# Causal attention: the corner mask of the first pass moves from TensorE products to a VectorE operation

## What was changed

The first pass of stage c issues no mask products. Its corner blocks are handled by one VectorE operation that adds a bf16 table (zeros for the first keys, the mask for the last 128), writes the sum back to the same bank and gives the row maximum. The other blocks keep the plain maximum. The table is set once, at the start of the stage. The second pass is as before.

```diff
-        blocks = sb("blocks", [3, 4, P], BF16) if causal else None
+        blocks = sb("blocks", [2, 4, P], BF16) if causal else None
+        corner_mask = sb("corner_mask", [BANK], BF16) if causal else None
...
                     q.wait_ge(emptied[n], use - 1)
-                    if corner:
-                        q.wait_ge(sem["blocks_cast"], 1)
-                    for m in range(4 if corner else 0):
-                        for twin in range(heads_at_once):
-                            part = slice(ROWS * (head + twin), ROWS * (head + twin + 1))
-                            e.matmul(banks[n + twin][:, wide - P + ROWS * m:wide], blocks[part, 0, m, :],
-                                     blocks[part, 1, m, ROWS * m:P], start=m == 0, stop=False,
-                                     skip_group_check=True, tile_position=(part.start, 0))
                     for twin in range(heads_at_once):
                         part = slice(ROWS * (head + twin), ROWS * (head + twin + 1))
                         made = e.matmul(banks[n + twin][:, 0:wide], q1[i % 2][part, P * t:P * (t + 1)],
-                                        kt[i % 3][part, BANK * c:hi], start=not corner, stop=True,
-                                        skip_group_check=corner, tile_position=(part.start, 0))
+                                        kt[i % 3][part, BANK * c:hi], start=True, stop=True,
+                                        tile_position=(part.start, 0))
                     made.then_inc(filled[n], 1)
...
                     if causal:
                         q.wait_ge(sem["dma_blocks"], 16)
-                        e.tensor_copy(blocks[:, :, :, :].rearrange("p n m q -> p (n m q)"),
-                                      blocks_f).then_inc(sem["blocks_cast"], 1)
+                        for n_block, source in enumerate((0, 2)):
+                            made = e.tensor_copy(blocks[:, n_block, :, :].rearrange("p m q -> p (m q)"),
+                                                 blocks_f[:, 4 * P * source:4 * P * (source + 1)])
+                            made.then_inc(*((sem["blocks_cast"], 1) if n_block else chain.step()))
+                        q.wait_ge(chip.constants_cast, 2)
+                        e.memset(corner_mask[:, 0:BANK - P], 0.0).then_inc(sem["corner_set"], 1)
+                        e.tensor_copy(corner_mask[:, BANK - P:BANK], chip.masks[:, 0:P]).then_inc(sem["corner_set"], 1)
...
                     q.wait_ge(filled[n], use)
-                    e.tensor_reduce(top2[i % 2][:, t, c, head:head + heads_at_once],
-                                    chip.psum[:, n:n + heads_at_once, 0:wide], AX.X, ALU.max).then_inc(emptied[n], 1)
+                    if causal and BANK * c + wide == widths[t]:
+                        q.wait_ge(sem["corner_set"], 2)
+                        made = e.tensor_tensor_reduce(banks[n][:, 0:wide], banks[n][:, 0:wide], corner_mask[:, BANK - wide:BANK],
+                                                      1.0, MASKED, ALU.add, ALU.max, top2[i % 2][:, t, c, head:head + 1])
+                    else:
+                        made = e.tensor_reduce(top2[i % 2][:, t, c, head:head + heads_at_once],
+                                               chip.psum[:, n:n + heads_at_once, 0:wide], AX.X, ALU.max)
+                    made.then_inc(emptied[n], 1)
```

More of the change, by code:

```diff
@@ L394, in mha_stage @@
     sem = chip.semaphores(name, "dma_weights dma_bias cleared top_cleared normed rotated biased zeroed k_split q_split "
-                                "v_copied rounded topped raised shifted valued finished dma_blocks blocks_cast")
+                                "v_copied rounded topped raised shifted valued finished dma_blocks blocks_cast "
+                                "corner_set")
     with ExitStack() as scope:
@@ L535, in tensor_ @@
                     wide = hi - BANK * c
-                    corner = causal and hi == widths[t]
                     for source in (("turn_k", i, c), ("turn_q1", i, t // TPB)):
@@ L565, in tensor_ @@
                             e.matmul(banks[n][:, lo:lo + ROWS * (m + 1)], blocks[rows_of, 0, m, :],
-                                     blocks[rows_of, 2, m, 0:ROWS * (m + 1)], start=m == 3, stop=False,
+                                     blocks[rows_of, 1, m, 0:ROWS * (m + 1)], start=m == 3, stop=False,
                                      skip_group_check=True, tile_position=(ROWS * g, 0))
```

## The computation

```python
def _L1_attn_ref(x, W_Q, W_K, W_V, W_O):
    NUM_HEADS, D_K = 16, 8
    ...
    Q, K, V = (proj(W_Q), proj(W_K), proj(W_V))
    cos, sin = _rope_tables(S, D_K)
    Q = _apply_rope(Q, cos, sin)
    K = _apply_rope(K, cos, sin)
    scores = jnp.einsum('bhsd,bhtd->bhst', Q, K) / jnp.sqrt(jnp.float32(D_K))
    causal = jnp.tril(jnp.ones((S, S), dtype=bool))
    scores = jnp.where(causal[None, None], scores, -jnp.inf)
    attn = jax.nn.softmax(scores, axis=-1)
    out = jnp.einsum('bhst,bhtd->bhsd', attn, V)
    out = out.transpose(0, 2, 1, 3).reshape(B, S, D_MODEL)
    return jnp.einsum('bsd,ed->bse', out, W_O)
```

## Baseline

| | |
|---|---|
| median of 3 runs | 5018.72 us (5011.31 to 5023.57) |
| the profiled execution: time, span | 5018.88 us, 5017.5 us |
| TensorE (PE) busy over the span | 4665.0 us, 93% |
| VectorE (DVE) busy | 4324.5 us, 86% |
| ScalarE (ACT) busy | 3291.3 us, 66% |
| GpSimd (POOL) busy | 2930.2 us, 58% |
| first and last maximum of stage c (L731) | start at 3851.6 and 4399.7 us |

### Its profile

One profiled execution on the slowest core, in us unless ns is written; L12 is line 12 of the kernel. 1 busy time (PEld: TensorE's weight loads), 2 busy tenths in 40 slices (PEclk: granted clock), 3 DMA queues, 4 the chain that ended last, 5 costly groups with the idle time before them and its releaser, 6 DMA issues.

```text
span 5017.5 us, 149633 instructions
## 1 busy us (share of the span) xinstructions
PE 4665.0 (93%) x62728; PEld 3234.6 (64%) x62728; DVE 4324.5 (86%) x8627; ACT 3291.3 (66%) x6490; POOL 2930.2 (58%) x3101
## 2 busy tenths in 40 slices
PE   6999997999999999999999999999996999989978
PEld 3444444777777777777777777777775555545467
DVE  7989997999999999999999999999986777768566
ACT  4888884666666666666666666666663777756632
POOL 1330305778877887788778777877872222016744
PEclk7999998999999999999999999999997999989989
DMA  0000100000000000000000000000000000000000
GB/s 25 2 2 1 34 6 25 23 10 12 13 27 11 12 13 27 10 13 14 26 13 16 13 27 11 12 13 10 8 5 27 2 2 2 2 17 1 1 1 18
DMA packets 51764, 63.72 MB, mean 13 GB/s; under 512 B 12820, under 2 KB 41258, under 8 KB 50322
## 3 DMA queue, kind: packets, MB, share of 16 engines
q1 hardware_dynamic: 51090, 54.14, 3.6%
HBM read 25.17 MB, written 4.19 MB: 6 GB/s over the span
## 4 chain that ended last, share of the span: by engine, by line
PE 54%; DVE 26%; ACT 9%; issue 8%; POOL 3%; DMA 0%; SPq 0%; DVEq 0%; POOLq 0%; ACTq 0%
PE psum L582 7%; PE psum L1182 6%; PE psum L1244 6%; PE psum L551 5%; PE psum L1227 4%; PE psum L1259 3%; DVE a_top L731 3%; PE psum L1191 3%; PE psum L1299 3%; DVE b_cross L1498 3%; DVE b_stat L1537 3%; PE psum L568 2%; DVE x L1531 2%; DVE x L1494 2%; DVE b_prob_t L1550 1%
## 5 line engine op out<-in xcount | busy, mean ns | idle before, releaser
L1651 POOL TENSOR_TENSOR x<-x,b_cross 128x512 f32<-128x512 f32 x768 | 984.4, 1285 | 58.3 <-DVE b_cross L1498 58.3
L1657 POOL TENSOR_TENSOR x<-x,b_norm 128x512 f32<-128x512 f32 x768 | 788.3, 1046 | 206.9 <-ACT b_norm L1338 206.0
L1259 PE MATMUL psum<-b_w_vo,b_mixed 128*128 128x128 f32 x6144 | 779.1, 275 | 0.3 <-issue 0.3
L1259 PEld LDWEIGHTS psum<-b_w_vo,b_mixed 128*128 128x128 f32 x6144 | 753.4, 192 | 26.8 <-issue 0.4
L731 DVE TENSOR_REDUCE a_top<-psum 128x2 f32<-128x1024 f32 x512 | 604.1, 1218 | 64.8 <-PE psum L551 61.1
L665 ACT ACTIVATE a_prob<-psum 128x512 f32<-128x512 f32 x1024 | 543.3, 598 | 60.1 <-PE psum L568 46.3
L1664 POOL TENSOR_TENSOR x<-x,b_stat 128x512 f32<-128x512 f32 x384 | 397.5, 1048 | 309.4 <-DVE b_stat L1542 309.0
L1331 ACT ACTIVATE b_square<-psum 128x512 f32<-128x512 f32 x768 | 462.6, 602 | 143.8 <-PE psum L1182 120.7
L1494 DVE TENSOR_TENSOR x<-psum,b_table 128x512 f32<-128x512 f32 x768 | 515.6, 671 | 16.3 <-ACT b_square L1331 15.6
L1380 ACT COPY b_mixed<-psum 128x512 f32<-128x512 f32 x768 | 439.6, 601 | 137.1 <-PE psum L1244 137.0
L1498 DVE TENSOR_TENSOR b_cross<-psum,b_table 128x512 f32<-128x512 f32 x768 | 521.9, 679 | 0.0
(11 more groups left out here) (354 smaller groups left out, 10678.5 us busy)
## 6 DMA issues: line engine op xcount, KB each, us to landing
b_prev<-b_xs_x SPq DMA_DIRECT2D x24, 384.0 KB
ab<-in_L_ffn_Wqkv SPq DMA_DIRECT2D x6, 1024.0 KB, 5.0
b_shifted_x<-y SPq DMA_DIRECT2D x24, 224.0 KB
b_shifted_f<-y SPq DMA_DIRECT2D x48, 112.0 KB, 2.1
ab<-in_L_ffn_Wqkv SPq DMA_DIRECT2D x6, 512.0 KB, 6.0
ab<-in_L_ffn_Wo SPq DMA_DIRECT2D x6, 512.0 KB, 7.3
b_prev<-b_xs_x SPq DMA_DIRECT2D x24, 112.0 KB
x<-in_L_attn_x SPq DMA_DIRECT2D x4, 512.0 KB, 6.5
```

What stands on the lines that cost most here:

```text
L1259: made = e.matmul(banks[n][:, 0:D], mixed[:, h, :], w_vo[l % 2][:, h, :], start=h == 0, stop=h == 2 * PAIRS - 1)
L1651: e.tensor_tensor(turned, turned, crossing, ALU.add).then_inc(sem["roped"], 1)
L1657: e.tensor_tensor(rh, rh, bcast(norm[i % 2][:, 1, HPC * c:HPC * (c + 1)], 2, LDIM), ALU.mult).then_inc(sem["scaled"], 1)
```

## Measured

The kernel needs nearly the same time, 0.23% less.

| | before | after |
|---|---|---|
| median | 5017.84 us (16 executions) | 5006.52 us (16 executions, 4996.53 to 5016.94) |
| ratio | | 0.9977, 95% interval 0.9969 to 0.9985 |
| the profiled execution: time, span | 5018.88 us, 5017.5 us | 5013.02 us, 5011.7 us |
| stage c, first to last row maximum | 3851.6 to 4399.7 us, 548 us | 3852.4 to 4393.5 us, 541 us |
| matmuls of TensorE | 62728 | 60680 |

The kernel is faster by 5017.84 - 5006.52 = 11.3 us, 0.23%. All 2,048 mask products of the first pass are gone. The interval of the ratio leaves out 1, so the change is clear of the noise, and small.

What follows compares the result with a forecast made beforehand. TensorE was taken to bound the causal stage: 60 us saved on mask products less 20 us of waiting gives 40 us net, so 5018.72 - 40 = 4979 us, range 4945 to 5022 us.

Steps and rivals of the forecast that it cites:

- the 60 us for the missing products: TensorE, causal stage's first pass: removing 2,048 mask products brings at most the chain's 72 us, counted as 60 us.
- 20 us of waits: Causal stage: with TensorE and VectorE near the same load and three banks tying them, 20 us of the gain become waiting.
- TensorE bounds the stage: Causal stage, about 3850 to 4400 us: TensorE is the limit, busy 531.67 of 550 us, against VectorE's 422.57.
- VectorE's price: First pass's 512 corner maxima: addition with maximum costs 0.03 to 0.15 us more each, 15 to 77 us of VectorE.
- The way to 5079 us: Rival: combined operation costs some 0.35 us more each, VectorE needs 602 us, stage about 610; chance of slower 0.14.
- The clock: Causal stage: mean granted clock of 0.96 read from the profile before; the sum has no term for a change.

## Looking back

### Why the prediction was wrong

The prediction was 4979 us, a gain of 40 us. The kernel took 5006.52 us against 5017.84 us, a gain of 11.3 us: the way was right, the time inside the range, and the size over three times too large. In what follows a unit is the work on four heads of one batch, of which the causal stage (stage c) has sixteen; its times are those of one and the same unit, at full granted clock.

**The main cause: the mask products hardly held TensorE up.** With the products left out alone, and the maxima as before, the kernel took 0.9955 of its time (4994.17 us against 5013.72 us), some 20 us less. The mechanism, TensorE freed and VectorE loaded a little, was right; the term that was mis-sized is the 60 us for the missing products. I had taken it from the chain of waits, where they hold 13.1% of 550 us, 72 us, and I had called these 72 us the most that they can bring and then taken off only a sixth. The chain gives each moment to one instruction, also where several run together, and a time that it gives to a line is not time that ends with the line. It held 13.1% for the first pass's mask products and 6.0% for the second pass's, which are made in like number and shapes. Taken out one set after the other, with VectorE's maxima cut to 128 columns, they were worth 28.4 us and 28.3 us. Together 105 us in the chain, 57 us on the clock.

What eight of them cost is read in the trace: a step of two corner heads (the first pass's corner blocks of two heads, with four mask products each) took 0.62 us before and 0.48 us after, 0.14 us less. A head's four products have 128 + 96 + 64 + 32 = 320 columns. Their mean rows last 229, 207, 192 and 178 ns, so a column more makes a row (207 - 178)/64 = 0.45 to (229 - 178)/96 = 0.53 ns longer, and 320 columns make 0.14 to 0.17 us, an estimate. So the 0.14 us are about those of one head, and the other head's, on other rows of the array, went along with them. The Trainium skill, "TensorEngine Tiling (Array Packing)", section "Tiling Modes", says that different tiles can execute weight loads and matmuls in parallel; the 0.14 us for two heads agree. With 256 such steps that makes 36 us at most, half of what the chain said.

**Part of the gain became waiting.** The prediction counted 20 us of waits for 60 us saved. The shorter steps are worth up to 36 us, and the kernel gained some 20 us, with the maxima as before. With the maxima cut to 128 columns, the same products are worth 28.4 us; per unit 1.51 us instead of 1.33, where the shorter steps alone would give 16 x 0.14 = 2.2 us. TensorE's waits for the maxima in stage c were, before the change, ahead of its products,

```profile
PE psum L551 <- DVE c_top L731: 13.7, 31, 0.6
...
PE psum L546 <- DVE c_top L731: 3.2, 11, 0.7
```

13.7 + 3.2 = 16.9 us, and after

```profile
PE psum L544 <- DVE c_top L734: 14.5, 33, 0.8
PE psum L544 <- DVE c_top L731: 13.6, 40, 0.6
```

14.5 + 13.6 = 28.1 us. Those ahead of its weight loads went from 63.7 to 83.7 us. This view names the engine, the line, what it waited for, and then the total in us, the times and the longest.

**"TensorE bounds the stage" was half of it.** The prediction read it from 531.67 busy us of 550. With all mask products in place and only the maxima cut to 128 columns, the kernel took 4990.70 us against 5021.88 us, 31 us less, of which some 22 us are seen at full clock. A unit was TensorE's work and VectorE's in turn, through three banks, and VectorE at 77% busy still set part of it. The Trainium skill, "Perfetto Trace Analysis", section "Identifying the Most-Contended Engine", says that matmul busy time is not a good measure of how close a kernel is to the roofline, the limit of the engine; the trace agrees, as 2,048 products of 178 to 229 ns left and TensorE's busy time fell by 11.3 us.

**VectorE's price was within the stated range.** The prediction had 0.03 to 0.15 us more for each of 512 operations and put 46 us into its sum. Busy time rose by 25.4 us, 0.05 us each, and the operation takes 719 ns over 512 columns where the plain maximum takes 684. Put into the kernel before by itself, the combined operation made it 0.20% longer, 10 us, of which longer units at full clock explain 16 x 0.30 = 5 us. The way to 5079 us, two cycles per element or a large fixed cost, did not happen.

**The clock was not in the sum.** The prediction left the granted clock of the stage at its 0.96. In the profiled executions it was 0.93 after the change, with five of fifteen units below 1.00 where the kernel before had one; three of the five took 4.8 us more than like units of the same kernel at 1.00. What lowers it stays open. With the products left out and plain maxima it was 0.93 too, again with five units below 1.00, yet with short maxima the kernels without products had one or two such units. With the products kept and the combined operation the profiled execution had one, yet the mean over its ten whole executions was 0.9686, against 0.9704 for 13 of the kernel before on the same chip. Each profile is one execution, and executions of the kernel before spread from 0.967 to 0.972.

What the clock costs can only be estimated. Over 20 executions of the kernel before, the two at 0.972 took 5009.0 us on the mean and the two at 0.967 took 5027.7 us, some 4 us for each 0.001. The 16 executions after have a mean of 0.9683, those 20 have 0.9699, which would go with about 6 us; they did not run beside each other, so this is loose.

Together, at full clock: 1.33 us per unit for the products, 0.30 us back for the operation, 1.03 us or some 16 us over sixteen units; less about 6 us that go with the clock, 10 us. Measured: 11.3 us. The first two terms are measured, the third is that estimate.

### What to carry to other kernels

A line's share in the chain of waits bounds what its removal brings only from above, and loosely where small products share TensorE: look at one step in the timeline, from its first instruction to the next step's, with and without the line's part, and multiply by the steps. Where two engines hand banks to each other, shortening one shows only part of its saving; busy shares of 97% and 77% seemed to leave VectorE out of it, yet cutting its maxima to 128 columns brought about as much per unit as leaving out TensorE's mask products (1.20 and 1.33 us).

### What the runs showed of the hardware

- A matmul of 32 rows and 32 to 128 columns has a row of 178 to 229 ns in the profile, yet eight of them, for two heads on different rows of the array, lengthened a step by only 0.14 us.
- The addition with maximum from PSUM, written back to PSUM, keeps the pace of the plain maximum: 315, 447, 582 and 719 ns for 128 to 512 columns, steps of 132 to 137 ns per 128 columns, where the plain maximum has 287, 417, 552 and 684 ns. Its accumulator read of 143 ns overlaps the next such operation, so the pace is 0.65 us at 512 columns.
- Moving one bank of seven from the ring of the exponentials and the other steps (four to three) to that of the first pass's maxima (three to four) made the kernel some 60 us slower. About 21 us of it are longer units at full clock (1.3 us each); the rest goes with a lower clock (a mean of 0.9585 against 0.9683).
